# Preparation of a graph-network kernel: node networks in chunks of four tiles, counts of samples in one block, tests and codes between, basis differences on GpSimd

**Profiler page.** How to read it: one execution, slowest core, us unless ns; L and a number is a source line. 1 busy time by engine, 2 the same in 40 slices (tenths; PEclk the granted TensorE clock), 3 DMA queues, 4 the chain that set the end, 5 groups by cost and what they waited for, 6 DMA issues and landing times.

```text
span 6026.0 us, 106114 instructions
## 1 busy us (share of the span) xinstructions
PE 5697.4 (95%) x35394; PEld 2930.7 (49%) x35394; DVE 2949.9 (49%) x5684; ACT 1973.2 (33%) x3498; POOL 3749.4 (62%) x3720
## 2 busy tenths in 40 slices
PE   0669999999999999997999999999999999999999
PEld 0334444444444444453555555555555555555555
DVE  5469999999999999954112112223111111112001
ACT  1447777777777777740000000000000000000000
POOL 1137777777777777736765665664665665665664
PEclk9669999999999999988999999999999999999999
DMA  4234444444444444426888888888888888888886
GB/s 150 72 94 137 139 140 140 135 141 141 139 137 140 140 135 146 135 77 239 322 313 297 315 314 300 314 316 302 311 319 298 318 318 311 318 318 305 293 301 235
DMA packets 510172, 1358.57 MB, mean 225 GB/s; under 512 B 266562, under 2 KB 294754, under 8 KB 447685
## 3 DMA queue, kind: packets, MB, share of 16 engines
q1 hardware_dynamic: 301572, 1152.25, 52.8%
q0 software_dynamic: 118400, 176.13, 11.4%
q10 hardware_dynamic: 89636, 22.73, 1.9%
HBM read 1169.03 MB, written 175.21 MB: 223 GB/s over the span
## 4 chain that ended last, share of the span: by engine, by line
PE 54%; POOL 0%; issue 0%; DVE 0%; ACT 0%; ACTq 0%; DVEq 0%
PE ps_a L1666 49%; PE ps_t L1709 1%; PE ps_t L1707 1%; PE ps_w L1628 1%; PE ps_t L1686 0%; PE ps_t L1711 0%; PE ps_a L1618 0%; POOL hb L1316 0%; POOL table L1318 0%; POOL table L1314 0%; POOL hb L1312 0%; ACT agg L1358 0%; PE ps_w L1639 0%; DVE h L119 0%; ACT agg L1354 0%
## 5 line engine op out<-in xcount | busy, mean ns | idle before, releaser
L1666 PE MATMUL ps_a<-ring,table 128*128 128x448 fp8e4 (+1 forms) x15778 | 3059.7, 353 | 45.4 <-POOL table L1318 34.4
L1306 POOL DMA_INDIRECT rows<-table_rows,gather_plan x2072 | 1997.0, 964 | 1192.7 <-issue 579.0
L1666 PEld LDWEIGHTS ps_a<-ring,table 128*128 128x128 f16 x15778 | 1512.9, 98 | 1383.6 <-issue 38.1
L720 POOL DMA_INDIRECT gathered<-u_source,plan x1568 | 1641.3, 1047 | 794.2 <-issue 609.2
L790 ACT CAST unit<-ps_c 128x490 fp8e4<-128x490 f32 (+1 forms) x2080 | 1301.1, 672 | 384.1 <-PE ps_c L943 346.4
L1485 DVE TENSOR_TENSOR far_agg<-far_agg,ps_w 128x64 f32 x518 | 114.9, 222 | 2124.6 <-PE ps_w L1628 2107.8
L877 DVE TENSOR_TENSOR z<-ps_b,u 128x512 f32<-128x512 f32 x1568 | 1054.2, 684 | 147.5 <-PE ps_b L970 130.3
L1354 ACT COPY agg<-ps_a 128x448 f32<-128x448 f32 (+1 forms) x161 | 85.3, 530 | 2762.3 <-PE ps_a L1666 2762.3
L981 PE MATMUL ps_m<-z,M_sb 128*64 128x512 f32 x3136 | 844.9, 617 | 0.9 <-ACT msg L768 0.9
L943 PE MATMUL ps_c<-cell_hot,lane_hot 128*128 128x490 f16 x2080 | 701.0, 372 | 8.5 <-ACT unit L790 4.9
L865 DVE TENSOR_SCALAR cell_hot<-iota_n,cell 128x490 f16<-128x490 f16 x2080 | 654.5, 366 | 0.0
(11 more groups left out here) (228 smaller groups left out, 3196.2 us busy)
## 6 DMA issues: line engine op xcount, KB each, us to landing
ring<-counts SPq DMA_DIRECT2D x462, 1848.0 KB
counts<-unit SPq DMA_DIRECT2D x160, 792.0 KB
dst_all<-dst_local SPq DMA_DIRECT2D x196, 256.0 KB
ring<-counts SPq DMA_DIRECT2D x21, 1584.0 KB
rows<-table_rows,gather_plan POOLq DMA_INDIRECT x2072
gathered<-u_source,plan POOLq DMA_INDIRECT x1568
table_rows<-table ACTq DMA_DIRECT2D x49, 448.0 KB
window<-u_target SPq DMA_DIRECT2D x392, 32.0 KB
```

The costliest lines, as they stand in the source:

```text
L720: pool.indirect_dma_start(gathered[g % 2][:, i, :, :].rearrange("p s d -> p (s d)"), None, Us, bass.IndirectOffsetOnAxis(ap=T["plan"][:, a ...
L1306: pool.indirect_dma_start(rows[:, s, t, :], None, G["tables"][n % 2], bass.IndirectOffsetOnAxis(ap=T["gather_plan"][:, at:at + 1], axis=0) ...
L1666: last = mm(ps_a[:, b, 0:width].rearrange("p (u c) -> p u c", c=UC), table[n % 2][:, k, :], cells, start=(k == 0), stop=(k == TILES - 1))
```

**Timings so far.**

| what | value |
|---|---|
| device time, median of 3 | 6038.07 us (6035.02 to 6045.37) |
| profiled execution, its own time | 6027.65 us |
| its span | 6026.0 us |
| busy share of the span: TensorE, VectorE, ScalarE, GpSimd | 95%, 49%, 33%, 62% |
| last basis piece: low half done on ScalarE | 75.54 us |
| finds by samples, 20 of them | 84.77 to 122.5 us |
| tests of the edge list on VectorE | 130.10 to 157.31 us |
| first round of indirect fetches, then its use | 124.86 to 167.57 us |
| groups, first transpose to last low half | 174.79 to 354.30 us |
| codes of the records, last eviction | 354.33 to 373.5 us |
| one basis piece: cast, difference, scaled cast | 1.51, 1.81, 1.52 us (ScalarE, VectorE, ScalarE) |
| LayerNorm of one group on VectorE | about 5.9 us in seven operations |
| low halves of four tiles on VectorE | 0.68, 0.43 and 0.43 us |

**Computes.**

```python
h = jnp.maximum(_layernorm(x, axis=-1), 0.0)
p1 = jnp.tanh(h @ pp_W1 + pp_b1) @ pp_W2 + pp_b2          # node network
inter = jnp.concatenate([p1[src], p1[dst]], axis=-1)      # per edge
inter = inter @ pi_W1 + pi_b1
inter = inter @ pi_W2 + pi_b2
i1 = jnp.einsum('ecb,eb->ec', (inter @ pi_W3).reshape(-1, 64, 8), basis)
i1 = jnp.tanh(i1 @ ii_W1 + ii_b1) @ ii_W2 + ii_b2
x = x + jax.ops.segment_sum(i1, dst, num_segments=12500)
```

**Change tried.** The finds and records cover only the blocks that are used (17 columns of 128 blocks for 20). The node networks run over 28 chunks of four tiles (two at the end of each group), skewed over the engines, with two PSUM banks for each step and three buffers of table halves. The basis work moves into the first 8 steps of that loop on ScalarE, its difference to GpSimd; VectorE's tests, codes and the later LayerNorms are placed between the chunks. The features are loaded in seven pieces ahead of most other inputs. In `dense`, GpSimd gets one more wait per group (last lines). The diff's core:

```diff
-BLOCKS = UNITS * UB
+BLOCKS = UD * UB
 BQ = -(-BLOCKS // P)
+PIECES = -(-BQ // 4)
...
+CHUNKS = 4 * GROUPS
+COLS = [4 * P, 4 * P, 4 * P, GC - 12 * P]
...
+        uv = [sb(f"uv{i}", [P, 4, 2, 2, 2, D], F16) for i in range(3)]
+        rest = [sb(f"rest{i}", [P, 4, 2, D], F32) for i in range(2)]
...
-        early = uv[:, :, :, :, :, :].rearrange("p k s h t d -> p (k s h t d)").bitcast(F32)
-        bas = [early[:, i * BW:(i + 1) * BW] for i in range(2)]
+        bas = [work[:, i * KW:i * KW + BW].bitcast(F32) for i in range(2)]
...
+            for i in range(BP):
+                pool.wait_ge(S["bas_hi"], i + 1)
+                nc.gpsimd.tensor_tensor(bas[i % 2], bas[i % 2], bas16[i % 2][:, 0, :], ALU.subtract).then_inc(S["bas_rest"], 1)
             pool.wait_ge(S["chunk_at"], 1)
+            pool.wait_ge(S["local"], 1)
...
+            root(0)
+            root(1)
+            basis_hi(0)
...
+            for i in range(CHUNKS + 3):
+                take_h(i)
+                if i < BP:
+                    basis_lo(i)
+                take_z1(i - 1)
+                if i + 1 < BP:
+                    basis_hi(i + 1)
+                take_z2(i - 2)
+                if i % 4 == 3 and 2 <= i // 4 + 2 < GROUPS:
+                    root(i // 4 + 2)
...
-            for i in range(BP):
-                dve.wait_ge(S["bas_hi"], i + 1)
-                nc.vector.tensor_tensor(bas[i % 2], bas[i % 2], bas16[i % 2][:, 0, :], ALU.subtract).then_inc(S["bas_rest"], 1)
...
+            dve.sem_inc(S["sampled"], 1)
+            scale(0)
...
+            for q in range(BQ):
+                find(q)
+            ch(nc.vector.tensor_scalar(found[:, :], found[:, :], -1.0, 0.0, ALU.add, ALU.max))
+            nc.vector.tensor_scalar(row_of[:, :], found[:, :], float(ROWS - 1), None, ALU.min).then_inc(S["chunk_at"], 1)
+            nc.vector.tensor_copy(T["bases"][:, 2:2 + 2 * EGROUPS], base[0:1, :])
...
+            for i in range(CHUNKS + 4):
+                if i % 4 == 2 and i // 4 + 2 < GROUPS:
+                    centre(i // 4 + 2)
+                lower(i - 4)
+                if i % 4 == 3 and i // 4 + 2 < GROUPS:
+                    scale(i // 4 + 2)
...
+                if i == 8:
+                    dve.wait_ge(S["chunk"], 16 * BQ)
+                    dve.wait_ge(S["bas_out1"], 16 * BP)
+                    ch(nc.vector.tensor_tensor(near[:, :, :], ends[:, :, :, 1], start_of, ALU.is_lt))
...
+                if i == 9:
+                    dve.wait_ge(S["keys"], 32)
+                    dve.wait_ge(S["bas_lo"], BP)
...
+                if 12 <= i < 12 + REACH:
+                    near_pair(i - 11)
...
+                if i == 16 + REACH:
+                    ch(nc.vector.tensor_reduce(out=faults[:, 2:3], in_=pairs_seen[:, 0:near_by], op=ALU.add, axis=AX.X))
+                    ch(nc.vector.tensor_scalar(faults[:, 2:3], faults[:, 2:3], 8.5, None, ALU.is_gt))
+                    dve.wait_ge(S["rec"], 16 * BQ)
+                    dve.wait_ge(S["kept"], 16)
+                    nc.vector.tensor_scalar(part[:, :, :], ends[:, :, :, 0], 7, None, ALU.logical_shift_right)
...
+            def first_layer(i):
+                if not inside(i):
+                    return
+                n = COLS[i % 4]
+                pe.wait_ge(S["tp_ev"], i + 1)
+                if i >= 2:
+                    pe.wait_ge(S["z1_ev"], i - 1)
+                pe.sem_inc(S["passed"], 1)
+                mm(psA[0:D, 2 + i % 2, 0:n], ppW1[:, :], hT[i % 2][:, 0:n], start=True, stop=True).then_inc(S["z1"], 1)
...
+            def tables(i):
+                if not inside(i):
+                    return
+                pe.wait_ge(S["z2_ev"], i + 1)
+                if i >= 2:
+                    pe.wait_ge(S["tb_lo"], i - 1)
+                pe.sem_inc(S["passed"], 1)
+                for j in range(COLS[i % 4] // P):
+                    last = mm(psB[:, 2 + i % 2, j * P:(j + 1) * P], p1T[i % 2][:, j * P:(j + 1) * P], Cab[:, :], start=True, stop=True)
+                last.then_inc(S["tb"], 1)
...
+            for i in range(CHUNKS + 3):
+                transpose_h(i)
+                first_layer(i - 1)
+                second_layer(i - 2)
+                tables(i - 3)
+
+            pe.wait_ge(S["tb_lo"], CHUNKS)
...
+                if g:
+                    pool.wait_ge(S["input"], g)
```

More of the change, by code:

```diff
@@ L209, in prepare @@
         near, far = sb("near", [P, BQ, P], F32), sb("far", [P, BQ, P], F32)
-        xc, sq, hst = (sb(n, [P, GT, D], F32) for n in ("xc0", "sq0", "hst0"))
+        xc, sq = (sb(n, [P, GT, D], F32) for n in ("xc0", "sq0"))
+        hst = [sb(f"hst{i}", [P, GT, D], F32) for i in range(2)]
         small = sb("small0", [P, 4, GT], F32)
[L212 to L215, removed]
+        hT, t1T = ([sb(f"{n}{i}", [D, 4 * P], F32) for i in range(2)] for n in ("hT", "t1T"))
+        p1T = [sb(f"p1T{i}", [D + 1, 4 * P], F32) for i in range(2)]
+        uv = [sb(f"uv{i}", [P, 4, 2, 2, 2, D], F16) for i in range(3)]
+        rest = [sb(f"rest{i}", [P, 4, 2, D], F32) for i in range(2)]
         ppW1, ppW2, piW2, iiW1 = (sb(n, [D, D], F32) for n in ("ppW1", "ppW2", "piW2", "iiW1"))
@@ L235, in prepare @@
         psB = ps("psB", [P, 4, 512])
+        ends = rec[:, :, :].rearrange("p q (e h) -> p q e h", h=2)
+        base = samples[:, :].rearrange("p (g t) -> p g t", t=HT)[:, :, 0]
         S = {n: sem("p_" + n) for n in (
-            "x keys srcT dT bas0 bas1 bas_hi bas_rest bas_lo bas_out0 bas_out1 targets local kept zrow w w0 iotas id0 ident dve wts wtsdone cab base basebc h_ready tp tp_ev z1 z1_ev z2 z2_ev tb tb_ev tb_lo low st xinit var root eps "
-            "chunk_at chunk rec_at rec cell lane turned turned_ev faults faultsum fault_out w2e w2e0 passed".split())}
+            "keys srcT dT bas0 bas1 bas_hi bas_rest bas_lo bas_out0 bas_out1 targets local kept zrow w w0 iotas id0 ident dve wts wtsdone cab base basebc sampled h_ready tp tp_ev z1 z1_ev z2 z2_ev "
+            "tb tb_hi tb_lo low st st0 st1 st2 xinit var root eps chunk_at chunk rec_at rec cell lane turned turned_ev faults faultsum fault_out w2e w2e0 passed".split())}
+        x_in = [sem(f"p_x{g}") for g in range(GROUPS)]
         n_weights = 15
@@ L243, in prepare @@
         records = pairs.rearrange("(r n) -> r n", n=2)
+        tiles_of = lambda i: slice(GT * (i // 4) + 4 * (i % 4), GT * (i // 4) + 4 * (i % 4) + COLS[i % 4] // P)
+        inside = lambda i: 0 <= i < CHUNKS
         blk = c.enter_context(nc.Block())
@@ L248, in _, with basis_out @@
             sp.dma_start(dT[:, :], w["dstT"]).then_inc(S["dT"], 16)
+            by_tile = x[0:(TILES - 1) * P, :].rearrange("(k p) d -> p k d", p=P)
+            for g in range(GROUPS):
+                last = min((g + 1) * GT, TILES - 1)
+                sp.dma_start(x_sb[:, g * GT:last, :], by_tile[:, g * GT:last, :]).then_inc(x_in[g], 16)
+            sp.wait_ge(S["xinit"], 1)
+            sp.dma_start(x_sb[0:TAIL, TILES - 1, :], x[(TILES - 1) * P:N_NODES, :]).then_inc(x_in[GROUPS - 1], 16)
             sp.dma_start(targets, w["dst_seq"][EG:2 * EG + EP + EG].rearrange("(p h e) -> p h e", h=4, e=EH)).then_inc(S["targets"], 16)
[L250 to L254, removed]
+            sp.wait_ge(S["zrow"], 1)
+            sp.dma_start(Ud[NP:NP + W, :], T["id_lo"][0:W, :].bitcast(F16).unsqueeze(1).to_broadcast([W, 2, P])).then_inc(S["st"], 16)
             def basis_in(i):
                 sp.dma_start(bas[i % 2], basis_rows[:, i * BW:(i + 1) * BW]).then_inc(S[f"bas{i % 2}"], 16)
-            for i in range(2):
-                basis_in(i)
-            for i in range(BP):
+            def basis_out(i):
                 sp.wait_ge(S["bas_lo"], i + 1)
@@ L266, in _, with store @@
                     basis_in(i + 2)
[L267 to L272, removed]
+            def store(i):
+                sp.wait_ge(S["low"], i + 1)
+                n = COLS[i % 4] // P
+                for s, to in enumerate((Us, Ud[0:NP, :])):
+                    sp.dma_start(to.rearrange("(k p) d -> p k d", p=P)[:, tiles_of(i), :], uv[i % 3][:, 0:n, s, :, :, :].rearrange("p k s h d -> p k (s h d)")).then_inc(S[f"st{i % 3}"], 16)
+            for i in range(2):
+                basis_in(i)
+            for r, t in ((w["src_row"], sA), (w["dst_row"], dA)):
+                lap = bass.AP(tensor=r.tensor, offset=r.offset, ap=[[SPAN, P], [1, KW]])
+                sp.dma_start(t[:, :], lap).then_inc(S["keys"], 16)
+            basis_out(0)
             sp.wait_ge(S["local"], 1)
             sp.dma_start(dst_local.rearrange("(p h e) -> p h e", h=4, e=EH), local).then_inc(S["kept"], 16)
[L275 to L278, removed]
+            for i in range(1, BP):
+                basis_out(i)
+                if i >= 4:
+                    store(i - 4)
+            sp.dma_start(T["plan"][:, 0:ETILES], w["srcT"]).then_inc(S["srcT"], 16)
+            for i in range(BP - 4, CHUNKS):
+                store(i)
             sp.wait_ge(S["kept"], 16)
@@ L282, in _ @@
```

(225 more changed lines are left out.)

89 lines of the change are left out of this document (47 added, 42 removed).

**After the run.** The kernel now needs 1.7% less time.

The changed kernel takes 5936.6 us (median of 4, 5935.15 to 5941.55) where the kernel before took 6036.55 us beside it (4 runs, 6034.05 to 6045.37): ratio 0.9833, 95% interval 0.9816 to 0.985, about 100 us less. The profiled execution of the change has a span of 5936.2 us.

The account below looks back on a forecast made before the run. VectorE's order was taken to bound the preparation. Start at 64 us, basis-paced chunks until 126, fetches near 148, 122 us of chunks and 11 of codes put the edge stage near 280 instead of 375.8; 5938 us, range 5905 to 5962.

Parts of the forecast that it names:

- forecast gain of 96 us: Preparation ahead of the edge stage: the edge stage begins near 280 us instead of 375.8, a gain of 96 us.
- The networks would start at 64 us.: Start of the network loop: after VectorE's setup, first two LayerNorms and 17 finds of about 1.89 us, at 64 us.
- Eight chunks paced by the basis at 7.8 us.: First eight chunks: two casts of 1.5 us, a tanh of 0.63, GpSimd's difference of some 4; until 126 us.
- The fetches land near 148 us and VectorE waits for them.: Step 8: GpSimd's 17 fetches, 1.87 us each after its last difference, land near 148 us; VectorE and the pipeline wait.
- About 20 more chunks in 122 us: Rest of the network loop: TensorE at the low clock takes 5.5 us a chunk, some 7 through VectorE's tests; 122 us.
- 11 us for the codes.: Between the last chunks and the edge stage: the codes take 11 us.
- The strongest way to slower: Network loop: semaphores prevent overlap, 28 chunks of about 10.6 us; 393 us with the rest, hence 6055 us; slower 0.02.
- Up to 130 us if the clock stays high.: Preparation: if the clock stays high or the stall hides, the gain is up to 130 us.
- The added wait in the dense stage costs nothing that shows.: Dense stage: the added wait follows GpSimd's own order and should cost nothing that shows.
- The reason given: Start of the networks: early, at 64 us, since basis and tests no longer stand ahead.

**Why the prediction was right.**

The forecast was 5938 us and the kernel took 5936.6; the edge stage was forecast for 280 us and began at 274.98, against 375.79 before. The preparation stands alone ahead of the edge stage, so its 100.8 us came through to the end: the medians differ by 99.95 us. That the two times agree to 1.4 us is partly luck: the forecast gain of 96 us, taken from 6038.07, gives 5942 and not 5938, and the terms behind it were off by 2 to 5 us in both directions.

The main cause: VectorE's finds no longer wait for the basis, nor does what follows them in VectorE's order. With all other work of the change in the order of before (the basis, the tests and the fetch wait ahead of the network loop, the codes behind it), the edge stage began at 300.96 us when the finds ran beside the basis and at 340.49 us when one more wait held them back until it was done: 39.5 us. The whole way, in measured steps of the edge stage's start:

- 375.79 us before.
- 363.31 with 17 columns alone (-12.5).
- 340.49 with the pipelined networks and GpSimd's differences as well, but the old order of work (-22.8). Of this, 16.1 us is the network loop, 179.3 us long with 17 columns alone and 163.2 here; 6.1 us is its earlier start.
- 300.96 when VectorE's finds also stop waiting for the basis (-39.5).
- 274.98 when basis, fetch wait, tests and codes also move between the chunks (-26.0).

Before, VectorE computed the basis differences itself and began its finds at 84.77 us; with the differences on GpSimd and the features loaded ahead of the basis, it begins them at 25.32. So the largest step, in this form, builds on the one before it, which took the differences off VectorE. The steps are those of this ladder; taken in another order their sizes may differ.

Point by point:

- **The networks would start at 64 us.** They started at 67.98. VectorE waited 8.59 us for the store of the zero rows before its first find, and the last instruction before the start, a 1x64 addition, took 2.80 us instead of 0.22 (see below).
- **Eight chunks paced by the basis at 7.8 us.** The eight casts lie between 63.05 and 115.19 us, 7.45 us apart on average. The path held: ScalarE waits for GpSimd's difference and GpSimd for ScalarE's next cast. Its terms did not: GpSimd's difference, put at some 4 us from its mean instruction elsewhere, took 2.98 to 3.18, and two casts without other waits lie 6.59 to 6.78 us apart. ScalarE's activation-table loads of 1.28 us, which the forecast left out, and single waits made up for most of it (8.02 and 8.25 us between casts with a load between them).
- **The fetches land near 148 us and VectorE waits for them.** It waited, for 15.99 us, until 143.12. The forecast's own terms give a later time than 148: seven chunks of 7.8 us from 64 us end at 118.6, the last difference comes after that, and 17 fetches at 1.87 us take 31.8 us, so over 150 us. But the fetches followed one another at 1.25 us: 1.87 is their distance beside VectorE's tests, and in the change VectorE stood idle beside most of them.
- **About 20 more chunks in 122 us, TensorE at 5.5 us a chunk, some at 7 for VectorE's tests.** From 143.1 to 266.7 us it was 123.6 us, including 5.0 us for the use of the fetches. The pace of 5.60 us was TensorE's: with the first layer issued twice a turn took 7.31 us. VectorE held up two turns, of 10.75 and 8.74 us.
- **11 us for the codes.** 8.3 us: the comparisons had gone into the loop, and only transposes, evictions and the fault sum were left.
- **The strongest way to slower, chunks one after another at 10.6 us,** did not come about: the skew let them follow at 5.60 us.
- **Up to 130 us if the clock stays high.** The granted clock was recorded at 1.00 all through the preparation, yet the gain stayed at 100.8 us. The products ran at 1.68 ns a column, the pace that they had before at a recorded 0.51 (see below), so the forecast's 5.5 us a chunk, taken from that stretch, was the right figure.
- **The added wait in the dense stage costs nothing that shows.** It was not tried by itself. What is left of the median after the edge stage's start is 5660.8 us before and 5661.6 us after, so no cost is seen, and one of a few microseconds is not ruled out.

The reason given was incomplete: the text put the early start down to basis and tests not standing ahead. With all of that ahead of the loop again and only the finds free of the basis, the kernel still took 5959.39 us beside 6032.67, and its edge stage began 74.8 us earlier than before, three quarters of the 100.8. Work moved into a loop was not free: the loop alone took 163.2 us and 198.7 with its passengers, so of 61.5 us taken from ahead of and behind it 35.5 came back inside.

**What to carry to other kernels.**

Where one engine's program order strings independent jobs together, look first for a job that waits only because of its place: moving 17 comparisons out from behind the basis pieces was worth 39.5 us here, pipelining the networks 16.1 us of their loop. When work is moved into a loop, price the loop with and without it; the gain is the time taken from outside less what the loop grows by. Look for the engine that paces each stretch, and not by its busy share alone: in the late chunks it was TensorE, busy for 63.83 of 66 us; from 150 to 200 us VectorE was busy for 48.48 of 50 us, yet most turns still took TensorE's 5.6 us, and one more product in each turn made nearly all of them longer.

**What was not expected of the hardware.**

**GpSimd's difference holds up some of VectorE's instructions.** From the timeline of the changed kernel, with the same operation (L477) once without and once with GpSimd beside it:

```profile
60.59 1.09 DVE L477 SCALAR_TENSOR_TENSOR sq<-xc 128x896 f32<-128x896 f32 x1
...
64.63 3.18 POOL L327 TENSOR_TENSOR work<-work,bas 128x1584 f32<-128x1584 f32 x1 [61.51 <-ACT bas L354]
65.08 2.80 DVE L531 TENSOR_TENSOR Cab<-Cab,pib 1x64 f32<-1x64 f32 x1 [0.54 <-ACT M_sb L408]
...
72.53 2.99 POOL L327 TENSOR_TENSOR work<-work,near 128x1584 f32<-128x1584 f32 x1 [4.73 <-ACT near L354]
72.57 3.90 DVE L477 SCALAR_TENSOR_TENSOR sq<-xc 128x896 f32<-128x896 f32 x1
...
102.17 3.03 POOL L327 TENSOR_TENSOR work<-work,near 128x1584 f32<-128x1584 f32 x1 [5.06 <-ACT near L354]
102.38 0.69 DVE L498 TENSOR_TENSOR rest<-psB,uv 128x512 f32<-128x512 f32 x1
...
103.11 2.38 DVE L500 TENSOR_SCALAR uv<-rest 128x512 f16<-128x512 f32 x1
```

L477 takes 3.90 us instead of 1.09, L500 2.38 instead of 0.43, each ending 0.1 to 1.0 us after GpSimd's instruction does; L498, with an operand from PSUM, keeps its 0.69 us, and with the basis work ahead of the loop the finds kept their 1.84 us beside the same differences. In that run it also went the other way round: a subtraction that VectorE had begun kept its time (2.28 us in the kernel before), and the difference that GpSimd began beside it took 3.92 us:

```profile
58.45 2.27 DVE L524 TENSOR_TENSOR far<-rec 99x2048 f16<-99x2048 int32 x1
...
59.66 3.92 POOL L324 TENSOR_TENSOR work<-work,near 128x1584 f32<-128x1584 f32 x1 [3.04 <-ACT near L351]
```

The Trainium skill's "GPSIMD Engine Reference", section "Specifications", says that GpSimd's SBUF interface is shared with VectorE and contends with VectorE's instructions that have two SBUF inputs or run in a two-port mode. L477 and the addition, each with two SBUF inputs, agree; in which mode L500 ran, no row shows. The 2.80 us addition put the start of the networks back by 2.6 us.

**The recorded clock and the products' pace disagree.** Load rows of TensorE give the intervals between products of 64x64 weights. In the kernel before at a recorded 1.00, products of 448 columns:

```profile
180.44 0.13 PEld L527 LDWEIGHTS psB<-hT,ppW 64*64 64x64 f32 x1 [0.24 <-issue]
180.81 0.13 PEld L527 LDWEIGHTS psB<-hT,ppW 64*64 64x64 f32 x1 [0.24 <-issue]
```

and in the changed kernel, also at a recorded 1.00, one of 512 columns:

```profile
127.67 0.23 PEld L642 LDWEIGHTS psB<-t1T,ppW 64*64 64x64 f32 x1 [0.63 <-issue]
128.53 0.23 PEld L642 LDWEIGHTS psB<-t1T,ppW 64*64 64x64 f32 x1 [0.62 <-issue]
```

0.37 us for 448 columns is 0.83 ns a column, 0.86 us for 512 is 1.68 ns, twice that, and the pace that the kernel before had at 0.51, where the loads for 448 columns lay 0.75 us apart (278.90 and 279.65 us). By this pace TensorE ran at the lower of its two levels (1.2 GHz) through the changed preparation.

In these two traces the disagreement ends with the record's first change. The kernel before is at a recorded 1.00 from its start, and the loads for products of 392 columns there lie 0.65 us apart (78.13 and 78.78 us), 1.66 ns a column; once its record has fallen (0.50 from 190 to 192 us) the two go together, with 0.91 and loads 0.37 us apart between 198 and 200 us, then 0.50 and 0.75 us. The changed kernel's record changes only after the preparation (0.52 from 276 to 290 us). The higher level served the kernel before in parts of its first two groups, 17.97 and 25.59 us from transpose to transpose where the later ones take 27.4.

The Trainium skill's "TensorE: Matmul & The Clock Gate", section "Seeing it yourself", warns that the records of the clock gate have been unreliable on this chip; these rows agree. Why the level did not rise although TensorE was busy for 97% of 200 to 266 us was not tried and stays open.

**The kernel's time varies by up to 21 us from run to run.** The 13 runs of the kernel before lie between 6019.41 and 6040.71 us. Its profiled execution took 6027.65 us, 8.9 less than the median beside the change, while that of the change took 5937.91, 1.3 more than its own; so the profiled spans differ by 89.8 us and the medians by 99.95. Which part of the kernel varies was not looked into.
